# Splitting the WKV numerators over ScalarE and GpSimd, with one PSUM bank of y per token tile

## The edit

In the channel tiles 0, 3, 5 and 7 of each batch the numerator's combination is split: ScalarE multiplies the transposed e^k v by e^u into a buffer of its own (NUM), GpSimd adds the scan's result, and VectorE combines only the denominator. The scans' results get two buffers, used in turn. In these steps VectorE scans the denominator first, and the numerator after ScalarE's read. y takes one whole PSUM bank for each token tile: four channel tiles are gathered in it, x is preloaded with one product 512 columns wide, and ScalarE evicts 512 columns at a time, twice a batch; the next preload of a bank waits for its eviction. GpSimd adds the two row sums, and ScalarE scales them to the mean.

```diff
+        STATE = [words(at, n).rearrange("p (a s) -> p a s", a=2)[:, :, 0:T] for at, n in ((12800, 1024), (12288, 2048))]
+        NUM = words(15872, T)
...
-        PW = 2 * P
-        acc = sb("acc", [P, NT, NT], F32)
+        PW = 4 * P
+        acc = sb("acc", [P, NT, 2], F32)
...
-        def y_at(t, p):
-            return psum[:, 4 + 2 * (p % 2) + t // 2, (t % 2) * PW:(t % 2 + 1) * PW]
+        def y_at(t):
+            return bank(4 + t)
...
+        BY_POOL = (0, 3, 5, 7)
...
# GpSimd
+                def add_state(b, s):
+                    pool.wait_ge(scans, 3 * (NC * b + s) + 3)
+                    pool.wait_ge(num_act, split_before(b, s) + 1)
+                    ge(pool, y_T, NC * b + s - 1)
+                    nc.gpsimd.tensor_tensor(ND[s % 2][:, 0, :], NUM, STATE[s % 2][:, 0, :], ALU.add
+                                            ).then_inc(num_pool, 1)
+                def x2_mean(b):
+                    pool.wait_ge(x2_ready, X2_PER * (b + 1))
+                    nc.gpsimd.tensor_tensor(x2s[:, :], acc[:, :, 0], acc[:, :, 1], ALU.add).then_inc(sum_ready, 1)
...
# ScalarE
                 def y_out(b, p):
-                    act.wait_ge(y_T, NC * b + 2 * p + 2)
-                    ge(act, nm2_ready, b)
+                    act.wait_ge(y_T, NC * b + 4 * p + 4)
+                    ge(act, sum_ready, b)
                     apart()
                     for t in range(NT):
-                        nc.scalar.activation(x_at(b)[:, t, p * PW:(p + 1) * PW], y_at(t, p), ACT.Identity,
+                        nc.scalar.activation(x_at(b)[:, t, p * PW:(p + 1) * PW], y_at(t), ACT.Identity,
                                              accum_out=acc[:, t, p:p + 1]).then_inc(x2_ready, 1)
+                def scale_num(b, s):
+                    n = NC * b + s
+                    act.wait_ge(kv_T, n + 1)
+                    ge(act, num_pool, split_before(b, s))
+                    nc.scalar.activation(NUM, bank(2 * (s % 2)), ACT.Identity, scale=eu[:, s:s + 1]
+                                         ).then_inc(num_act, 1)
...
                     for s in range(NC):
+                        if s < NC - 1:
+                            if s + 1 in BY_POOL:
+                                scale_num(b, s + 1)
+                        elif not last and 0 in BY_POOL:
+                            scale_num(b + 1, 0)
                         reciprocal(NC * b + s, s)
+                        if s == 0 and not first:
+                            y_out(b - 1, 1)
+                        if s == 4:
+                            y_out(b, 0)
...
-                        if s == 1 and not first:
-                            y_out(b - 1, 3)
-                        if s in (3, 5, 7):
-                            y_out(b, (s - 3) // 2)
...
# VectorE
+                    if s in BY_POOL:
+                        nc.vector.tensor_copy(state[:, 1, 0:1], kv[:, 1, 0:1])
+                        scan_one(state, kv, s, 1)
+                        dve.wait_ge(num_act, split_before(b, s) + 1)
+                        nc.vector.tensor_copy(state[:, 0, 0:1], kv[:, 0, 0:1]).then_inc(scans, 1)
+                        scan_one(state, kv, s, 0)
+                    else:
+                        nc.vector.tensor_copy(state[:, :, 0:1], kv[:, :, 0:1]).then_inc(scans, 1)
+                        for a in range(2):
+                            scan_one(state, kv, s, a)
+                    part = slice(1 if s in BY_POOL else 0, 2)
+                    dve.wait_ge(scans, 3 * n + (2 if s in BY_POOL else 3))
                     ge(dve, y_T, n - 1)
-                    nc.vector.scalar_tensor_tensor(out=ND[s % 2], in0=kv, scalar=eu[:, s:s + 1],
-                                                   in1=STATE[:, :, 0:T], op0=ALU.mult, op1=ALU.add
+                    nc.vector.scalar_tensor_tensor(out=ND[s % 2][:, part, :], in0=kv[:, part, :], scalar=eu[:, s:s + 1],
+                                                   in1=state[:, part, :], op0=ALU.mult, op1=ALU.add
                                                    ).then_inc(nd_ready, 1)
...
-                        if s == 2 and not first:
-                            x2_mean(b - 1)
...
# TensorE
-                    p, at = s // 2, (s % 2) * P
-                    if s % 2 == 0:
-                        ge(pe, x2_ready, X2_PER * b + 4 * p - 4)
+                    p, at = s // 4, (s % 4) * P
+                    if s % 4 == 0:
                         for t in range(NT):
-                            nc.tensor.matmul(y_at(t, p), identf[:, :], x_at(b)[:, t, p * PW:(p + 1) * PW],
-                                             start=(t % 2 == 0), stop=False, skip_group_check=True)
+                            ge(pe, x2_ready, X2_PER * b + 4 * p - 3 + t)
+                            nc.tensor.matmul(y_at(t), identf[:, :], x_at(b)[:, t, p * PW:(p + 1) * PW],
+                                             start=True, stop=False, skip_group_check=True)
```

More of the change, by code:

```diff
@@ L112, in flamingo_wkv_ffn @@
         EK = [words(8192 + i * 2048, 2048).rearrange("p (t c) -> p t c", t=NT) for i in range(2)]
-        STATE = words(12288, 2 * T).rearrange("p (a s) -> p a s", a=2)
-        ND = [words(13312 + i * 1024, 1024).rearrange("p (a s) -> p a s", a=2) for i in range(2)]
-        TGI = words(15360, P)
+        STATE = [words(at, n).rearrange("p (a s) -> p a s", a=2)[:, :, 0:T] for at, n in ((12800, 1024), (12288, 2048))]
+        ND = [words(13824 + i * 1024, 1024).rearrange("p (a s) -> p a s", a=2) for i in range(2)]
+        NUM = words(15872, T)
+        TGI = sb("tgi", [P, P], F32)[:, :]
         SQ = [words(E_W + i * D, D) for i in range(2)]
@@ L221, in flamingo_wkv_ffn @@
         nm2_ready, tgi_ok = sem("nm2_ready"), sem("tgi_ok")
+        num_act, num_pool, sum_ready = sem("num_act"), sem("num_pool"), sem("sum_ready")
         kv_T, scans, nd_ready, recip, y_ready, y_T, x2_ready = (
@@ L254, in flamingo_wkv_ffn, with split_before @@
         LAST = NB - 1
+        BY_POOL = (0, 3, 5, 7)
+        def split_before(n_batch, s):
+            return len(BY_POOL) * n_batch + sum(k < s for k in BY_POOL)
         EKV_DVE = (2, 3)
-        X2_PER = 16
+        X2_PER = 8
         X2_SQUARE = {3: (0,), 4: (1,), 6: (2, 3)}
@@ L556, in ekv, with divide, batch @@
                         nc.gpsimd.tensor_tensor(v, v, EK[hf][:, t, :], ALU.mult).then_inc(ekv_ready, 1)
-                def divide(n, s):
+                def divide(b, n, s):
                     pool.wait_ge(recip, n + 1)
+                    if s in BY_POOL:
+                        pool.wait_ge(num_pool, split_before(b, s) + 1)
                     nd = ND[s % 2]
                     nc.gpsimd.tensor_tensor(nd[:, 0, :], nd[:, 0, :], nd[:, 1, :], ALU.mult).then_inc(y_ready, 1)
-                def batch(b, gen, gen_next, par, last):
+                def batch(b, gen, gen_next, par, first, last):
                     for s in range(NC):
+                        if s in BY_POOL:
+                            add_state(b, s)
                         if s < 2:
                             ekv(b, gen, par, 1, (2 * s, 2 * s + 1))
+                        if s == 3 and not first:
+                            x2_mean(b - 1)
                         if s == 3 and not last:
@@ L570, in batch @@
                             ekv(b + 1, gen_next, 1 - par, 0, (2 * s - 10, 2 * s - 9))
-                        divide(NC * b + s, s)
+                        divide(b, NC * b + s, s)
                         if last and s >= CH:
@@ L579, in _ @@
                 ekv(0, 1, 0, 0, (0, 1))
-                batch(0, 1, 1, 0, False)
+                batch(0, 1, 1, 0, True, False)
                 with pool.Fori(0, (NB - 2) // 2) as it:
                     own.enter(2 * POOL_LINKS, it)
-                    batch(2 * it + 1, it + 1, it + 2, 1, False)
-                    batch(2 * it + 2, it + 2, it + 2, 0, False)
+                    batch(2 * it + 1, it + 1, it + 2, 1, False, False)
+                    batch(2 * it + 2, it + 2, it + 2, 0, False, False)
                 own.leave((NB - 2) // 2)
-                batch(LAST, NB // 2, None, 1, True)
+                batch(LAST, NB // 2, None, 1, False, True)
                 pool.wait_ge(am_ready, 1)
@@ L690, in y_out, with x2_mean @@
                 def y_out(b, p):
-                    act.wait_ge(y_T, NC * b + 2 * p + 2)
-                    ge(act, nm2_ready, b)
+                    act.wait_ge(y_T, NC * b + 4 * p + 4)
+                    ge(act, sum_ready, b)
                     apart()
                     for t in range(NT):
-                        nc.scalar.activation(x_at(b)[:, t, p * PW:(p + 1) * PW], y_at(t, p), ACT.Identity,
+                        nc.scalar.activation(x_at(b)[:, t, p * PW:(p + 1) * PW], y_at(t), ACT.Identity,
                                              accum_out=acc[:, t, p:p + 1]).then_inc(x2_ready, 1)
+                def x2_mean(b):
+                    act.wait_ge(sum_ready, b + 1)
```

(42 more changed lines are left out.)

## The program it belongs to

```python
# x, ctx: (8, 512, 1024) f32
k = layernorm(x); v = ctx
w = -exp(time_decay); u = time_first          # one per channel
# per batch and channel, over the 512 tokens t:
#   y_t = (A_t + e^(u+k_t) v_t) / (B_t + e^(u+k_t))
#   A_t+1 = e^w A_t + e^(k_t) v_t ;  B_t+1 = e^w B_t + e^(k_t)
x = x + tanh(g_xattn) * y
h = int8_linear(layernorm(x), w1, b1)         # 1024 -> 4096
x = x + tanh(g_ffn) * int8_linear(gelu(h), w2, b2)   # 4096 -> 1024
# int8_linear: quantised per tensor (input) and per channel (weight)
```

## Where the time went without the edit

| | before |
|---|---|
| time, median of 3 | 1214.18 us (1213.83 to 1214.28) |
| profiled execution | 1213.08 us, span 1211.0 us |
| PE busy | 1077.0 us (89%) |
| DVE busy | 933.9 us (77%) |
| ACT busy | 639.1 us (53%) |
| POOL busy | 399.0 us (33%) |
| L901 DVE scans | x128, 1200 ns each |
| L906 DVE combination of 1024 columns | x64, 1284 ns each |
| L561 POOL product | x64, 1270 ns each |

### Profiler output for the unedited kernel

One profiled execution on the slowest core, in us unless ns is written; L12 is line 12 of the kernel. 1 busy time (PEld: TensorE's weight loads), 2 busy tenths in 40 slices (PEclk: granted clock), 3 DMA queues, 4 the chain that ended last, 5 costly groups with the idle time before them and its releaser, 6 DMA issues.

```text
span 1211.0 us, 18316 instructions
## 1 busy us (share of the span) xinstructions
PE 1077.0 (89%) x5425; PEld 588.8 (49%) x5425; DVE 933.9 (77%) x1193; ACT 639.1 (53%) x952; POOL 399.0 (33%) x360
## 2 busy tenths in 40 slices
PE   1778767776669999999999999979999999999998
PEld 1667656665535544444444444433444444444443
DVE  5999999999778766655556464798788878887883
ACT  3788888886679533333333333344554355445530
POOL 2565565555400133323242223511131113112211
PEclk9888898888779999999999999989999999999999
DMA  7244445333113699997978889986777677767752
GB/s 278 90 147 182 178 169 208 130 147 139 43 57 110 205 301 306 304 307 242 293 221 276 261 274 280 291 288 215 279 271 247 248 278 266 249 248 281 260 191 104
DMA packets 183425, 268.36 MB, mean 222 GB/s; under 512 B 70320, under 2 KB 135904, under 8 KB 181600
## 3 DMA queue, kind: packets, MB, share of 16 engines
q1 hardware_dynamic: 183392, 267.97, 65.9%
HBM read 151.54 MB, written 100.66 MB: 208 GB/s over the span
## 4 chain that ended last, share of the span: by engine, by line
PE 68%; DVE 14%; issue 9%; ACT 5%; POOL 2%; DMA 1%; DVEq 0%; ACTq 0%; SPq 0%; POOLq 0%
PE psum L1423 30%; PE psum L1454 27%; DVE arena L901 5%; PE psum L1397 4%; PE psum L1467 4%; DVE arena L906 3%; PE psum L1331 2%; DVE bns L924 1%; ACT arena L705 1%; ACT arena L712 1%; PE psum L1354 1%; ACT arena L696 1%; DVE mx L960 1%; ACT arena L687 1%; POOL arena L561 1%
## 5 line engine op out<-in xcount | busy, mean ns | idle before, releaser
L1423 PE MATMUL psum<-arena 128*128 128x512 bf16 x1776 | 383.6, 379 | 0.0
L1454 PE MATMUL psum<-arena 128*128 128x512 f16 x1520 | 330.9, 379 | 1.8 <-ACT arena L862 1.8
L1423 PEld LDWEIGHTS psum<-arena 128*128 128x128 bf16 x1776 | 173.8, 98 | 209.3
L824 ACT ACTIVATE arena<-psum,cols,sc 128x1024 f32<-128x1024 f32 x111 | 133.6, 1204 | 251.4 <-PE psum L1423 238.4
L1454 PEld LDWEIGHTS psum<-arena 128*128 128x128 f16 x1520 | 148.7, 98 | 181.4 <-ACT arena L862 2.3
L1117 DVE TENSOR_REDUCE hmax<-arena 128x1024 f32 (+1 forms) x111 | 134.3, 1218 | 127.3 <-ACT arena L824 126.7
L845 ACT ACTIVATE arena<-arena,one 128x1024 f32<-128x1024 f32 x125 | 152.4, 1238 | 78.8 <-DMA arena<-h_spill 74.6
L639 POOL TENSOR_TENSOR arena<-arena 128x1024 f32<-128x1024 f32 x32 | 83.3, 2610 | 298.9 <-DMA arena<-x_spill 277.8
L901 DVE TENSOR_TENSOR_SCAN arena<-dec,psum 128x511 f32<-128x511 f32 x128 | 148.3, 1200 | 0.3 <-issue 0.3
L1200 DVE TENSOR_SCALAR arena<-arena 128x1024 f16<-128x1024 f32 x128 | 113.0, 888 | 42.2 <-ACT arena L845 42.1
L1331 PE MATMUL psum<-identf,arena 128*128 128x128 f32 x513 | 81.8, 311 | 62.4 <-DVE arena L906 30.5
(11 more groups left out here) (132 smaller groups left out, 1136.3 us busy)
## 6 DMA issues: line engine op xcount, KB each, us to landing
arena<-h_spill SPq DMA_DIRECT2D x128, 512.0 KB, 4.6
h_spill<-arena SPq DMA_DIRECT2D x112, 512.0 KB, 4.5
arena<-in_L_ffn_w_dram SPq DMA_DIRECT2D x36, 512.0 KB, 4.8
arena<-in_ctx_dram SPq DMA_DIRECT2D x16, 1024.0 KB, 11.8
x_spill<-arena SPq DMA_DIRECT2D x8, 2048.0 KB, 6.6
arena<-x_spill SPq DMA_DIRECT2D x32, 512.0 KB, 5.5
out_dram<-arena SPq DMA_DIRECT2D x32, 512.0 KB, 2.6
arena<-in_x_dram SPq DMA_DIRECT2D x7, 2048.0 KB, 8.0
```

Source lines behind the costliest of these rows:

```text
L824: nc.scalar.activation(HST[slot].rearrange("p (a s) -> p a s", a=2), psum[:, 2 * (slot % 2):2 * (slot % 2) + 2, :], ACT.Gelu, scale=sc1[:, ...
L1423: last = nc.tensor.matmul(bank(2 * (slot % 2) + h), W1S[jj][:, c, :], xqT(2 * tg_ + h)[:, c, :], start=(c == 0), stop=(c == NC - 1))
L1454: last = nc.tensor.matmul(bank(k), lhs[:, i, :], rhs[:, i, :], start=(i == 0 and not onto), stop=(i == KH - 1), skip_group_check=onto)
```

## Timing with the edit

Slower: a run takes 0.65% more time than it did.

| | before | after |
|---|---|---|
| median | 1214.23 us (1213.83 to 1214.28) | 1221.74 us (1221.34 to 1223.49) |
| ratio, 95% interval | | 1.0065 (1.0048 to 1.0083) |
| profiled execution, span | 1213.08 us, 1211.0 us | 1221.34 us, 1219.6 us |
| DVE busy over the span | 933.9 us | 906.3 us |
| ACT busy over the span | 639.1 us | 648.6 us |

The kernel became slower, by 7.5 us, although VectorE, the engine that bounded the stage, is busy for 27.6 us less.

What follows compares the result with a forecast made beforehand. VectorE was taken to bound the recurrence, 39.0 of 40 us busy. Savings of 20 us, less 10 of new waits and 2 of tail, left 8: 1206 us from 1214, between 1196 and 1217.

Steps and rivals of the forecast that it cites:

- the bounds and the savings: VectorE, 39.0 of 40 us busy, bounds the recurrence; it saves 2.5 us of a 37.2 us batch, 20 over eight.
- halves of the combination: On VectorE, four of eight channel steps lose half of 1284 ns, gaining one copy: 2.0 us a batch saved.
- the mean: Leaves VectorE, saving about 0.5 us a batch with its two short waits.
- ScalarE's load: ScalarE goes from 32.2 to 34.2 us a batch: four more reads, shorter evictions; VectorE's new load is 34.7.
- Two engines so nearly full will wait: ScalarE at 34.2 us a batch and VectorE at 34.7, feeding each other each step, will wait.
- The new waits of 1 to 1.5 us a batch: From nearly full ScalarE and VectorE and preloads of x waiting for evictions; 8 to 12 us in all.
- The preload burst as the way to the slow side: Two bursts a batch at the lower clock, behind late evictions, each hold VectorE 2 us; 1221 us, slower's chance 0.17.
- The tail: After the last batch, a longer tail costs 2 us.

## Looking back

### Why the prediction was wrong

**The main cause.** The change lost 7.5 us (1214.2 to 1221.7) by the order of work on ScalarE. In step 4 of each batch the evictions of y, gathered into one burst, stand ahead of ScalarE's square of the second token tile, and the burst must wait for y of step 3, the newest. VectorE, which takes its instructions in order, then stood 3.9 to 4.4 us before the maximum of that square in six batches, 25.3 us in all, where it had not waited for a square before. Up to the end of the stage VectorE was busy for 23.0 us less and idle for 30.1 us more. With the square moved ahead of the burst alone the kernel took 1210.1 us and this wait was gone; with the maximum moved one step later on VectorE alone, 1213.0; with GpSimd's coefficients of the next layernorm moved behind the product of step 3 alone, 1209.6; with the last two together, 1197.7, with 0.4 us of waits a batch left. Taken apart, the split alone ran in 1202.4 us and the single banks with their gathered evictions alone in 1229.8, against 1213.4 for the kernel before.

**What the bounds and the savings were.** Right in kind and nearly in size. I had VectorE bound the stage and saved 2.0 us a batch by halves of the combination and 0.5 by the mean. Read from the timelines, a split step is 0.64 us shorter (3.82 to 3.18 us from one step's first copy to the next), so 2.6 a batch, and the mean gave 0.3: 2.9 against 2.5 forecast. Over eight batches that is 23 us against the 20 of the prediction, and the 23.0 us that VectorE is busy for less in the stage agree with it. ScalarE's load was put 2.0 us a batch higher and rose by 1.2 (252.8 to 262.1 us up to the last mean).

**Two engines so nearly full will wait.** This step missed. ScalarE's fullness cost little: with the split alone it was busy for 38.3 of 40 us, and VectorE waited 0.8 us a batch; with the waits cured it was 37.7 of 40, and VectorE waited 0.4. In the changed kernel itself ScalarE was busy for only 34.1 of 40 us. A busy share says how much room there is, and not whether the next instruction in the queue is one that can run.

**The new waits of 1 to 1.5 us a batch.** This is the term that failed: the wait for the square alone was 4.2 us a batch. I had priced the preload burst, and had taken ScalarE's blocks by their sums. I did not go through ScalarE's program of step 4 in order: reciprocal, eviction, exponentials, square; nor ask what y of step 3 waits for. In the kernel before GpSimd's coefficients, 2.8 us from first to last, already stood ahead of the product of step 3, but they held it up for only 0.7 us, and the eviction in step 3 took y of steps 0 and 1 only, which were long done: ScalarE's evictions had no idle time before them between 80 and 280 us. In the changed kernel, where an addition of 1.27 us for the split numerator stands ahead of the coefficients, they held the product up for 2.4 us, and the eviction now depended on the newest y. On the same point the Trainium skill's page "PSUM — Partial Sum Buffer", section "Engine vs sequencer instructions", says that the queues of ScalarE, VectorE and GpSimd are strictly first in, first out; the trace agrees: ScalarE sat idle for 2.32 us before an eviction while the square behind it could have run, as it did once it was put ahead.

**The preload burst as the way to the slow side.** I gave the slow side as 1221 us, by two preload bursts a batch that each hold VectorE up by 2 us, with a chance of 0.17. The time came out there by luck, as the way was another. The bursts are real but lay behind the wait for the square: with the maximum moved one step later, VectorE waited 2.8 us a batch for y of step 4, behind a preload burst of 4.49 us (1213.0 us). In the kernel with the banks and no split one burst took 6.57 us at a granted clock of 0.56 where another took 3.60 at 1.00, and VectorE waited 1.07 us for the long one. So both holds are real and they overlap; their sizes can't be added. I had named the danger for one instruction and not for the queue that it shares.

**The tail.** I had 2 us; the wait ahead of the last mean grew from 4.5 to 7.1 us, 2.6 us, with the last evictions 2.43 us in place of 1.58 and the rest in GpSimd's additions between its roundings of the weights.

**The sum.** Of the span's 8.6 us between the two profiled executions, the stage up to the last mean holds 7.15 (329.02 to 336.17 us). The other 1.4 us lie behind it, in code that is the same, and are not explained here.

### What to carry to other kernels

When work is gathered into a larger burst, write down each engine's program around the burst in order and ask, for every instruction behind it, who waits for that one; the burst's first instruction now waits for the newest of its inputs, and all that follows inherits the wait. Look as well at what stands ahead of that newest input on a third engine, even one that is a third idle: 3 us of small work a batch cost 12 us here. A slower kernel with less work on its bounding engine was here a sign of order rather than of cost, and moving single pieces of other work is then worth trying before the change is given up: two pieces moved turned 1221.7 into 1197.7 us. Run the halves of a change apart as well: the split alone gave 11 us, and it was the gathering that took them away.

### What was new of the hardware

An eviction of 512 columns from PSUM with row sums took 596 ns where 256 columns took 369 ns, so gathering saved 142 ns in 738; reading the sums is a further 0.2 us that overlaps the next eviction in the timeline (0.58 us from one to the next). ScalarE could be kept busy for 38.3 of 40 us beside a VectorE at 38.4 of 40. And TensorE's burst of eight preload products went with the granted clock, in the kernel with the banks and no split: 3.60 us at 1.00 (from 204.64 us), 4.88 us at 0.74 (from 164.20) and 6.57 us at 0.56 (from 184.85). The long one came after evictions and waits that had left TensorE idle for 1 to 2 us at a time.
